# Two expert layers of a Trainium2 kernel: one selector product a layer in place of one a chunk, and the scaled h in PSUM

## Chip, cores and metric

The program runs on the 8 cores of one Trainium2 chip. Each core works alone, on two of the four 128-token tiles of one of four sequences. The metric is device time in us of the slowest core.

## What is computed

Two transformer layers on x of 4 x 512 x 256, each of an attention and a mixture of experts, in float32. The change is in the expert layers, cut to this:

```python
# layer 0: 8 experts, D = 256, F = 256, all 512 tokens of a sequence on each core
gate = jnp.einsum('btd,edf->betf', x, Wg)
up = jnp.einsum('btd,edf->betf', x, Wu)
h = jax.nn.silu(gate) * up
e_out = jnp.einsum('betf,efd->betd', h, Wd)
out = jnp.einsum('bte,betd->btd', weights, e_out)
# layer 1: 16 experts, F = 176, own 256 tokens; and a shared expert of 352 without a weight
h = silu(einsum('td,edh->teh', xf, w1)) * einsum('td,edh->teh', xf, w3)
y = einsum('teh,ehd,te->td', h, w2, cw)
z = silu(xf @ sw1) * (xf @ sw3) @ sw2
```

`weights` and `cw` are routing weights, one for each token and expert, zero for most.

## The kernel before

`experts` builds one expert layer for all engines. The hidden rows of all experts, side by side, are cut into chunks of 128 rows: 16 in layer 0 (n = 512 tokens), 25 in layer 1 (n = 256). Tokens run along the free dimension, so a chunk's gate and up products are [128 rows, n] tiles in PSUM, and a token's routing weight has to be multiplied into rows that lie on partitions.

A product of float32 precision is three matmuls (`mm3`, lines 71 to 73): hi x hi, hi x lo and lo x hi. Each weight chunk comes by DMA into a slot of `WeightStream`; ACT rounds it to `ring_hi` (line 158), POOL subtracts to get `ring_lo` (line 164).

A chunk goes so: PE `product` gate, then up (6 matmuls each); ACT `sil` = silu(gate) (line 663); DVE `gated`: `gat` = up x sil (line 732); DVE scaled: `h` = weight rows x gat (line 763); ACT `h_hi` = rounded h (line 681); DVE `low`: `h_lo` = h - h_hi (line 756); PE `down` (6 matmuls for two token tiles, 12 for four), which adds into the layer's output in PSUM. The weight rows come from `spread` (line 800): a matmul of a 0/1 table `sel` of the chunk with `wT`, the transposed routing weights in three bf16 parts, lays each row's weight out over the partitions, in one of two PSUM banks (6 and 7) in turn. In layer 0 two chunks belong to one expert and share a spread (8 of them); in layer 1 a chunk touches up to two experts and each has its own (25), the shared expert's rows getting a weight of one.

The engines run their own programs in the order written; only semaphores tie them. PE is `ahead` chunks (4 or 8) in front with gate and up products:

```python
        for c in range(chunks):
            if c + 2 < chunks:
                spread(c + 2)
            if 1 <= c < chunks - ahead:
                up(c + ahead)
            if c >= 1:
                down(c - 1)
```

In front of that loop stand the layer norm (`moments`, `normalised` on DVE, two halves of the tokens), the transposes of `xhat` (line 817), fillers that keep PE busy (`keep_clock`, line 80), the router's product (`routed`, `folded`), and the routing weights on DVE, which end in `wx` (line 750). POOL takes up a run of `ring_lo` when `wx` is there. At layer 0's beginning DVE also does the end of the attention before: `rest` (y_lo, line 428) and the residual adds (`added`, line 455), whose PSUM comes from PE's `projected`.

## Time and profile before

| | us |
|---|---|
| median of 3 runs | 255.83 (255.67 to 256.22) |
| profiled execution | 256.54 |
| its span, slowest core (5) | 254.2 (cores: 251.9 to 254.2) |
| first expert layer | about 41 to 121 |
| second expert layer | about 185 to 251 |

Times in the trace are us from the span's start. PE is TensorE, PEld its weight loads, DVE VectorE, ACT ScalarE, POOL GpSimd. L12 is line 12 of the kernel. Matmuls overlap in the records, so the distance from start to start is what one takes, not its duration. Of a stretch the granted clock is given as a share: 1.00 is 2.4 GHz, 0.50 is 1.2 GHz.

### The profile page before, as it was taken

To read this page: it belongs to the slowest core of one execution; us is meant where nothing else is said; L and a number is where in the kernel's file an instruction comes from. 1 tells how busy PE (TensorE), PEld (TensorE's weight loads), DVE (VectorE), ACT (ScalarE), POOL (GpSimd) and SP (SyncE) were. 2 spreads that over 40 slices of the span, in tenths; PEclk is the share of its full clock that TensorE was granted. 3 is DMA by queue.
4 is the path that set the end of the run, shared out by engine and by line. 5 is a ranking of instruction groups with operands and counts; after the bars stand their busy time and mean duration, and the time that the engine had idled before them with its cause. 6 is when DMAs were issued, how large, how long until landed. Compare 5 with 4: busy or idle time off the path is not lost.

```text
span 254.2 us, 4692 instructions; the slowest of 8 cores (251.9 to 254.2 us)
## 1 busy us (share of the span) xinstructions
PE 234.5 (92%) x1686; PEld 186.5 (73%) x1686; DVE 180.7 (71%) x443; ACT 127.2 (50%) x251; POOL 123.6 (49%) x137
## 2 busy tenths in 40 slices
PE   7598998799999999999899999989979989999994
PEld 2577865487787888889378545655738979999993
DVE  2879777667895758555868787882576989965472
ACT  2479963252435344437151357857425466666341
POOL 7318860202998444449600368205514079998200
PEclk9799999999999999999999999999999999999999
DMA  6999400970033241427600000000049405660001
GB/s 143 285 319 295 159 3 0 274 233 3 0 86 102 63 124 64 125 62 170 204 0 0 3 0 1 4 0 4 0 140 259 160 1 143 177 163 19 3 0 41
DMA packets 10166, 24.35 MB, mean 96 GB/s; under 512 B 1824, under 2 KB 3360, under 8 KB 10016
## 3 DMA queue, kind: packets, MB, share of 16 engines
q1 hardware_dynamic: 10144, 24.07, 32.5%
q8 instruction: 13, 0.21, 0.3%
q14 instruction: 9, 0.07, 0.1%
HBM read 23.80 MB, written 0.26 MB: 95 GB/s over the span
## 4 chain that ended last, share of the span: by engine, by line
PE 62%; DVE 20%; POOL 7%; ACT 5%; issue 3%; DMA 2%; SPq 0%; DVEq 0%; ACTq 0%
PE psum L71 14%; PE psum L72 13%; PE psum L73 13%; PE psum L80 3%; PE psum L1423 3%; POOL ring_lo L164 2%; PE psum L1461 2%; PE psum L1447 2%; DMA x<-in_x 2%; DVE psum L1272 2%; PE psum L527 2%; PE psum L800 2%; POOL l_w_lo L117 2%; DVE x_gat L732 1%; PE psum L1450 1%
## 5 line engine op out<-in xcount | busy, mean ns | idle before, releaser
L164 POOL TENSOR_TENSOR ring_lo<-ring_raw,ring_hi 128x128 fp32r<-128x128 f32 (+2 forms) x96 | 88.0, 950 | 59.7 <-ACT ring_hi L158 26.5
L71 PE MATMUL psum<-x_xT_hi,ring_hi 128*128 128x256 f32 (+1 forms) x166 | 56.8, 342 | 0.4 <-POOL ring_lo L164 0.4
L72 PE MATMUL psum<-x_xT_lo,ring_hi 128*128 128x256 f32 (+1 forms) x166 | 53.5, 323 | 0.0
L73 PE MATMUL psum<-x_xT_hi,ring_lo 128*128 128x256 f32 (+1 forms) x166 | 53.5, 322 | 0.0
L756 DVE TENSOR_TENSOR x_h_lo<-x_h,x_h_hi 128x256 fp32r<-128x256 f32 (+1 forms) x41 | 42.1, 1027 | 1.6 <-ACT x_h_hi L681 1.6
L663 ACT ACTIVATE x_sil<-psum 128x256 f32<-128x256 f32 (+1 forms) x41 | 18.9, 466 | 44.6 <-PE psum L73 44.5
L732 DVE TENSOR_TENSOR x_gat<-psum,x_sil 128x256 f32<-128x256 f32 (+1 forms) x41 | 21.5, 525 | 24.0 <-PE psum L73 23.3
L158 ACT ACTIVATE ring_hi<-ring_raw 128x768 fp32r<-128x768 f32 x41 | 33.6, 838 | 5.0 <-DMA ring_raw<-in_f 5.0
L71 PEld LDWEIGHTS psum<-x_xT_hi,ring_hi 128*128 128x128 f32 x166 | 31.5, 190 | 3.2 <-POOL ring_lo L164 0.7
L73 PEld LDWEIGHTS psum<-x_xT_hi,ring_lo 128*128 128x128 f32 x166 | 31.2, 188 | 2.8
L72 PEld LDWEIGHTS psum<-x_xT_lo,ring_hi 128*128 128x128 f32 x166 | 31.4, 189 | 2.3
L71 PE MATMUL psum<-ring_hi,x_h_hi 128*128 128x256 f32 x114 | 32.7, 287 | 0.0
L72 PE MATMUL psum<-ring_lo,x_h_hi 128*128 128x256 f32 x114 | 31.9, 279 | 0.0
L73 PE MATMUL psum<-ring_hi,x_h_lo 128*128 128x256 f32 x114 | 31.7, 278 | 0.0
L681 ACT ACTIVATE x_h_hi<-x_h 128x256 fp32r<-128x256 f32 (+1 forms) x41 | 20.3, 496 | 8.1 <-DVE x_h L763 4.7
L763 DVE TENSOR_TENSOR x_h<-psum,x_gat 128x256 f32<-128x256 f32 (+1 forms) x41 | 21.3, 519 | 3.2 <-PE psum L800 3.0
L80 PE MATMUL psum<-conb 128*128 128x512 bf16 (+1 forms) x85 | 21.6, 380 | 1.0 <-DVE x L775 0.8
L71 PEld LDWEIGHTS psum<-ring_hi,x_h_hi 128*128 128x128 f32 x114 | 21.5, 189 | 0.7 <-DVE x_h_lo L756 0.2
L72 PEld LDWEIGHTS psum<-ring_lo,x_h_hi 128*128 128x128 f32 x114 | 21.5, 188 | 0.5
L73 PEld LDWEIGHTS psum<-ring_hi,x_h_lo 128*128 128x128 f32 x114 | 21.4, 188 | 0.0
L1272 DVE CUSTOM_DVE_ANT_0 psum<-psum,conb 128x512 f32<-128x512 f32 (+1 forms) x32 | 17.3, 579 | 2.4 <-PE psum L1423 2.3
L1142 ACT ACTIVATE a_prob<-psum 128x512 f32<-128x512 f32 x24 | 14.2, 597 | 8.0 <-PE psum L1450 7.9
(307 smaller groups left out, 413.7 us busy)
## 6 DMA issues: line engine op xcount, KB each, us to landing
ring_raw<-in_f SPq DMA_DIRECT2D x41, 384.0 KB, 4.7
l_rope<-in_rope SPq DMA_DIRECT2D x1, 1092.5 KB, 10.7
e_sel<-in_sel SPq DMA_DIRECT2D x1, 800.0 KB, 12.8
l_w_raw<-in_w SPq DMA_DIRECT2D x1, 768.0 KB, 5.5
con<-in_con SPq DMA_DIRECT2D x1, 528.5 KB, 7.7
x<-in_x SPq DMA_DIRECT2D x2, 256.0 KB, 4.2
a_w_raw<-in_w SPq DMA_DIRECT2D x1, 512.0 KB, 7.5
e_sel<-in_sel SPq DMA_DIRECT2D x1, 512.0 KB, 8.4
```

Of the source, the lines that this page charges most:

```text
L71: pe.matmul(out, w_hi, x_hi, start=first, stop=False, skip_group_check=True)
L72: pe.matmul(out, w_hi, x_lo, start=False, stop=False, skip_group_check=True)
L73: return pe.matmul(out, w_lo, x_hi, start=False, stop=last, skip_group_check=True)
L80: pe.matmul(unread, left, right, start=True, stop=True, skip_group_check=True)
L158: act.activation(self.of(c).hi[:, :], self.of(c).raw[:, :], ACT.Copy).then_inc(self.s["high"], 1)
L164: last = pool.tensor_tensor(self.of(c).lo[:, part], self.of(c).raw[:, part], self.of(c).hi[:, part].bitcast(f32), ALU.subtract)
L663: act.activation(sil[c % DEEP][:, :], gate_at(c), ACT.Silu).then_inc(s["silu"], 1)
L681: act.activation(h_hi[c % HB][:, :], h[c % HB][:, :], ACT.Copy).then_inc(s["h_hi"], 1)
L732: dve.tensor_tensor(gat[c % NG][:, :], up_at(c), sil[c % DEEP][:, :], ALU.mult).then_inc(s["gated"], 1)
L756: dve.tensor_tensor(h_lo[c % HB][:, :], h[c % HB][:, :], h_hi[c % HB][:, :].bitcast(f32), ALU.subtract).then_inc(s["h_lo"], 1)
L763: dve.tensor_tensor(h[c % HB][:, :], bank(6 + spread_of[c] % 2)[:, 0:n], gat[c % NG][:, :], ALU.mult).then_inc(s["scaled"], 1)
L1272: last = dve.tensor_tensor_reduce(score, score, later, 1.0, -BIG, ALU.add, ALU.max, mx[:, slot, h:h + 1])
```

## The change

- **One spread a layer.** The host lays the hidden rows out anew: every chunk of 128 rows holds rows of every expert, 16 of each of 8 in layer 0, 8 of each of 16 in layer 1. So the weight rows are the same for all routed chunks. One matmul makes them in bank 6, and DVE reads them from there for every chunk. The tables `sel` shrink from 512 and 800 KB to 32 KB each. In layer 1 the last three chunks are the shared expert's and are not scaled: h is `gat` itself.
- **h in PSUM.** The scaled h goes to PSUM: bank 7 alone in layer 0 (HW = 1), banks 7 and 1 in turn in layer 1 (HW = 2), in place of three SBUF tiles. With one bank DVE does `low` of the chunk before first, then scaled.
- **Order.** At layer 0's beginning the first residual add goes ahead of the second `rest`, and the norm's small steps (`roots`) and the second half's `moments` go ahead of `xhat`; the six fillers before the second transposes become one. In layer 1 the gate product of chunk 8 goes ahead of the wait for `wx`.

```diff
@@ -445,8 +445,8 @@
         gated(1)
         rest(0)
         scaled(1)
+        added(dve, 0)
         rest(1)
-        added(dve, 0)
 
     def added(dve, f):
 
@@ -621,12 +621,10 @@
     at_fold = C_FOLD0 if n_exp == E0 else C_FOLD1
     fold = con[0:2 * n_exp, at_fold:at_fold + n_exp]
     logits = bank(6)[:, 0:tiles * n_exp]
-    spread_of = {}
-    spreads = []
-    for c in range(chunks):
-        if not (n_exp == E0 and c % (F0 // P)):
-            spreads.append(c)
-        spread_of[c] = len(spreads) - 1
+    routed_chunks = n_exp * (F0 if n_exp == E0 else F1) // P
+    weights = bank(6)[:, 0:n]
+    HW = 1 if n == T else 2
+    h = [bank(i)[:, 0:n] for i in (7, 1)[:HW]]
 
     def gpsimd(pool):
         pool.wait_ge(small_in, small_dmas)
@@ -643,6 +641,9 @@
+    by_half = HT > 1
+    h_of = lambda c: h[c % HW] if c < routed_chunks else gat[c % NG][:, :]
@@ -675,10 +676,13 @@
         act.wait_ge(s["wT_psum"], 1)
         act.activation(wT[:, :], bank(7)[0:WR, :].bitcast(bf16)[:, 0:n], ACT.Copy).then_inc(s["wT"], 1)
         for c in range(chunks):
-            act.wait_ge(s["scaled"], c + 1)
+            if c < routed_chunks:
+                act.wait_ge(s["scaled"], c + 1)
+            else:
+                act.wait_ge(s["gated"], c + 1)
             if c >= HB:
                 act.wait_ge(stream.s["used"], first_chunk + c - HB + 1)
-            act.activation(h_hi[c % HB][:, :], h[c % HB][:, :], ACT.Copy).then_inc(s["h_hi"], 1)
+            act.activation(h_hi[c % HB][:, :], h_of(c), ACT.Copy).then_inc(s["h_hi"], 1)
             if c in rounded:
                 stream.high(act, first_chunk + rounded[c])
@@ -699,12 +703,14 @@
             dve.wait_ge(s["moments"], f + 1)
             dve.tensor_scalar(ve[:, tiles_of(f)], mv[:, tiles_of(f), 1], EPS, None, ALU.add).then_inc(s["var_eps"], 1)
 
-        def normalised(f):
+        def roots(f):
             of_half = tiles_of(f)
             dve.wait_ge(s["rstd0"], f + 1)
             step(dve.scalar_tensor_tensor(n1[:, of_half], r0[:, of_half], -0.5, r0[:, of_half], ALU.mult, ALU.mult))
             step(dve.tensor_tensor(n2[:, of_half], n1[:, of_half], ve[:, of_half], ALU.mult))
             step(dve.scalar_tensor_tensor(rstd[:, of_half], n2[:, of_half], 1.5, r0[:, of_half], ALU.add, ALU.mult))
+        def normalised(f):
             for i in range(f * HT, (f + 1) * HT):
                 last = dve.tensor_scalar(xhat[:, i, :], x[:, i, :], mv[:, i, 0:1], rstd[:, i:i + 1], ALU.subtract, ALU.mult)
             last.then_inc(s["xhat"], 1)
@@ -714,15 +720,21 @@
             dve.tensor_tensor(xT_lo[:, :, of(f)], turned(f), xT_hi[:, :, of(f)].bitcast(f32), ALU.subtract).then_inc(s["xT_lo"], 1)
 
         moments(0)
-        add_second(dve, 1)
+        if by_half:
+            roots(0)
+            add_second(dve, 1)
+            moments(1)
+        else:
+            add_second(dve, 1)
+            roots(0)
         normalised(0)
-        moments(1)
+        if not by_half:
+            moments(1)
+        roots(1)
         normalised(1)
         rest(0)
         rest(1)
         step(dve.memset(wx[:, :, 3 * n_exp:], 0.0))
-        if n_exp == E1:
-            step(dve.memset(wx[:, :, 3 * E1:3 * E1 + 1], 1.0))
 
         def gated(c):
             dve.wait_ge(s["up_psum"], c + 1)
@@ -753,15 +765,18 @@
 
         def low(c):
             dve.wait_ge(s["h_hi"], c + 1)
-            dve.tensor_tensor(h_lo[c % HB][:, :], h[c % HB][:, :], h_hi[c % HB][:, :].bitcast(f32), ALU.subtract).then_inc(s["h_lo"], 1)
+            dve.tensor_tensor(h_lo[c % HB][:, :], h_of(c), h_hi[c % HB][:, :].bitcast(f32), ALU.subtract).then_inc(s["h_lo"], 1)
+        dve.wait_ge(s["spread_psum"], 1)
         for c in range(chunks):
-            dve.wait_ge(s["gated"], c + 1)
-            dve.wait_ge(s["spread_psum"], spread_of[c] + 1)
-            if c >= HB:
-                dve.wait_ge(s["h_lo"], c - HB + 1)
-            dve.tensor_tensor(h[c % HB][:, :], bank(6 + spread_of[c] % 2)[:, 0:n], gat[c % NG][:, :], ALU.mult).then_inc(s["scaled"], 1)
-            if c >= 1:
+            if c >= 1 and HW == 1:
+                low(c - 1)
+            if c < routed_chunks:
+                dve.wait_ge(s["gated"], c + 1)
+                if c >= HW:
+                    dve.wait_ge(s["h_lo"], c - HW + 1)
+                dve.tensor_tensor(h_of(c), weights, gat[c % NG][:, :], ALU.mult).then_inc(s["scaled"], 1)
+            if c >= 1 and HW > 1:
                 low(c - 1)
             if c + ahead - 1 < chunks:
                 gated(c + ahead - 1)
@@ -792,13 +807,6 @@
-        def spread(c):
-            if c in spreads:
-                m = spread_of[c]
-                if m >= 2:
-                    pe.wait_ge(s["scaled"], spreads[m - 1])
-                pe.matmul(bank(6 + m % 2)[:, 0:n], sel[:, c * P:(c + 1) * P], wT[:, :], start=True, stop=True).then_inc(s["spread_psum"], 1)
@@ -831,12 +839,14 @@
-        by_half = HT > 1
         pe.wait_ge(small_in, small_dmas)
         for f in range(2):
             for step in ("stats", "var_eps", "rstd0"):
                 pe.wait_ge(s[step], f + 1)
-                keep_clock(pe, bank(5), *spare)
+                if f == 0 or not by_half:
+                    keep_clock(pe, bank(5), *spare)
+            if f == 1 and by_half:
+                keep_clock(pe, bank(5), *spare, 1)
             transposed(f)
         pe.wait_ge(s["r_lo"], 1)
         pe.wait_ge(s["xT_lo"], 1)
@@ -850,18 +860,18 @@
         product(0, "up_psum")
         for c in range(1, ahead):
             up(c)
+        if not by_half:
+            product(ahead, "gate_psum")
         pe.wait_ge(s["wx"], 1)
         for i in range(tiles):
             last = pe.transpose(bank(7)[0:WR, :].bitcast(bf16)[:, i * P:(i + 1) * P], wx[:, i, :], conb[:, M_ID:M_ID + P])
         last.then_inc(s["wT_psum"], 1)
-        product(ahead, "gate_psum")
+        product(ahead, "gate_psum" if by_half else "up_psum")
         pe.wait_ge(s["wT"], 1)
-        spread(0)
-        spread(1)
-        product(ahead, "up_psum")
+        pe.matmul(weights, sel[:, :], wT[:, :], start=True, stop=True).then_inc(s["spread_psum"], 1)
+        if by_half:
+            product(ahead, "up_psum")
         for c in range(chunks):
-            if c + 2 < chunks:
-                spread(c + 2)
             if 1 <= c < chunks - ahead:
                 up(c + ahead)
             if c >= 1:
@@ -1824,12 +1827,21 @@
-    side = lambda w: w.transpose(1, 0, 2).reshape(D, -1)
-    host["f0"] = by_chunk(side(a["L0_ffn_Wg"]), side(a["L0_ffn_Wu"]), a["L0_ffn_Wd"].reshape(-1, D), CH0)
+    def side(w):
+        n_exp, _, f = w.shape
+        return w.reshape(n_exp, D, f * n_exp // P, P // n_exp).transpose(1, 2, 0, 3).reshape(D, n_exp * f)
+    def below(w):
+        n_exp, f, _ = w.shape
+        return w.reshape(n_exp, f * n_exp // P, P // n_exp, D).transpose(1, 0, 2, 3).reshape(n_exp * f, D)
+    host["f0"] = by_chunk(side(a["L0_ffn_Wg"]), side(a["L0_ffn_Wu"]), below(a["L0_ffn_Wd"]), CH0)
-                          pad(np.concatenate([a["L1_ffn_w2"].reshape(-1, D), a["L1_ffn_sw2"]], 0), n1, D), CH1)
+                          pad(np.concatenate([below(a["L1_ffn_w2"]), a["L1_ffn_sw2"]], 0), n1, D), CH1)
```

The order on the engines, at three places. DVE at the beginning of the first expert layer, before; a_y_lo is written by `rest`, x by `added`, x_st, x_mv and x_ve by `moments`, x_n and x_rstd are the small steps. The first row is the second `rest`:

```order
L428 TENSOR_TENSOR a_y_lo<-a_y,a_y_hi 128x2x256
L455 TENSOR_TENSOR x<-x,psum 128x512
L693 BN_STATS x_st<-x 128x6 x2
L697 BN_AGGR x_mv<-x_st 128x2 x2
L700 TENSOR_SCALAR x_ve<-x_mv 128x2
L455 TENSOR_TENSOR x<-x,psum 128x512
L705 SCALAR_TENSOR_TENSOR x_n<-x_r 128x2
L706 TENSOR_TENSOR x_n<-x_n,x_ve 128x2
L707 SCALAR_TENSOR_TENSOR x_rstd<-x_n,x_r 128x2
L709 TENSOR_SCALAR x_xhat<-x,x_mv,x_rstd 128x256 x2
```

The same place in the changed kernel, where the xhat of half 0 is the row behind the last one shown:

```order
L455 TENSOR_TENSOR x<-x,psum 128x512
L428 TENSOR_TENSOR a_y_lo<-a_y,a_y_hi 128x2x256
L697 BN_STATS x_st<-x 128x6 x2
L701 BN_AGGR x_mv<-x_st 128x2 x2
L704 TENSOR_SCALAR x_ve<-x_mv 128x2
L709 SCALAR_TENSOR_TENSOR x_n<-x_r 128x2
L710 TENSOR_TENSOR x_n<-x_n,x_ve 128x2
L711 SCALAR_TENSOR_TENSOR x_rstd<-x_n,x_r 128x2
L455 TENSOR_TENSOR x<-x,psum 128x512
L697 BN_STATS x_st<-x 128x6 x2
L701 BN_AGGR x_mv<-x_st 128x2 x2
L704 TENSOR_SCALAR x_ve<-x_mv 128x2
```

The add of half 0 has moved ahead of y_lo, and the second add and all moments of half 1 ahead of the xhat of half 0.

DVE at the first chunks of that layer, before (x_h is scaled's output, x_gat the gating product's):

```order
L763 TENSOR_TENSOR x_h<-psum,x_gat 128x512
L732 TENSOR_TENSOR x_gat<-psum,x_sil 128x512
L763 TENSOR_TENSOR x_h<-psum,x_gat 128x512
L756 TENSOR_TENSOR x_h_lo<-x_h,x_h_hi 128x512
L732 TENSOR_TENSOR x_gat<-psum,x_sil 128x512
L763 TENSOR_TENSOR x_h<-psum,x_gat 128x512
L756 TENSOR_TENSOR x_h_lo<-x_h,x_h_hi 128x512
```

The same in the changed kernel, where psum<-psum,x_gat is scaled:

```order
L778 TENSOR_TENSOR psum<-psum,x_gat 128x512
L744 TENSOR_TENSOR x_gat<-psum,x_sil 128x512
L768 TENSOR_TENSOR x_h_lo<-psum,x_h_hi 128x512
L778 TENSOR_TENSOR psum<-psum,x_gat 128x512
L744 TENSOR_TENSOR x_gat<-psum,x_sil 128x512
L768 TENSOR_TENSOR x_h_lo<-psum,x_h_hi 128x512
L778 TENSOR_TENSOR psum<-psum,x_gat 128x512
```

Each x_h_lo has moved ahead of the next chunk's scaled and reads h from PSUM.

PE in the second expert layer around the transposes of the routing weights (x_wx), before; ring_hi and ring_lo are weights, so three rows are half a gate or up product:

```order
L73 MATMUL psum<-x_xT_hi,ring_lo 128x256
L855 MATMUL psum<-conb,x_wx 128x128 x2
L71 MATMUL psum<-x_xT_hi,ring_hi 128x256
L72 MATMUL psum<-x_xT_lo,ring_hi 128x256
L73 MATMUL psum<-x_xT_hi,ring_lo 128x256
L71 MATMUL psum<-x_xT_hi,ring_hi 128x256
L72 MATMUL psum<-x_xT_lo,ring_hi 128x256
L73 MATMUL psum<-x_xT_hi,ring_lo 128x256
L800 MATMUL psum<-x_wT,e_sel 128x256 x2
```

The same in the changed kernel:

```order
L71 MATMUL psum<-x_xT_hi,ring_hi 128x256
L72 MATMUL psum<-x_xT_lo,ring_hi 128x256
L73 MATMUL psum<-x_xT_hi,ring_lo 128x256
L867 MATMUL psum<-conb,x_wx 128x128 x2
L71 MATMUL psum<-x_xT_hi,ring_hi 128x256
L72 MATMUL psum<-x_xT_lo,ring_hi 128x256
L73 MATMUL psum<-x_xT_hi,ring_lo 128x256
L71 MATMUL psum<-x_xT_hi,ring_hi 128x256
L72 MATMUL psum<-x_xT_lo,ring_hi 128x256
L73 MATMUL psum<-x_xT_hi,ring_lo 128x256
L871 MATMUL psum<-x_wT,e_sel 128x256
```

The first three rows of the changed kernel are the end of the gate product of chunk 8, which stood behind the transposes; its up product is behind them now, and one selector product (L871) stands for 25.

## Rows read from the trace of the kernel before

**Rows 1.** The page, part 1: busy us (share of the span) and instructions, by engine.

```profile
PE 234.5 (92%) x1686; PEld 186.5 (73%) x1686; DVE 180.7 (71%) x443; ACT 127.2 (50%) x251; POOL 123.6 (49%) x137
```

**Rows 2.** Table of stretches: length, busy us (instructions) of PE, PEld, DVE, ACT, POOL; clock; DMA.

```profile
62.00:79.50 17.50, 17.09 (x95) 13.86 (x93) 15.48 (x17) 7.55 (x12) 17.34 (x9) 1.00 0.15 45
79.50:113.00 33.50, 33.50 (x189) 28.98 (x190) 19.57 (x23) 14.61 (x23) 14.93 (x10) 1.00 0.32 95
...
210.00:245.00 35.00, 35.00 (x296) 34.11 (x295) 25.23 (x52) 19.70 (x44) 25.65 (x14) 1.00 0.35 92
```

**Rows 3.** Timeline of PE, chunk 8: start, us, instruction, in brackets idle time and releaser.

```profile
79.42 0.50 PE L71 MATMUL psum<-x_xT_hi,ring_hi 128*128 128x512 f32 x1 [0.41 <-POOL ring_lo L164]
79.75 0.39 PE L72 MATMUL psum<-x_xT_lo,ring_hi 128*128 128x512 f32 x1
79.98 0.40 PE L73 MATMUL psum<-x_xT_hi,ring_lo 128*128 128x512 f32 x1
```

**Rows 4.** Timelines of PE and POOL at the second layer's routing weights.

```profile
204.66 0.29 PE L855 MATMUL psum<-conb,x_wx 128*128 128x128 bf16 x2 [0.78 <-DVE x_wx L750]
...
207.08 0.28 PE L800 MATMUL psum<-x_wT,e_sel 128*128 128x256 bf16 x1 [0.31 <-DVE x_h L763]
...
204.69 1.83 POOL L164 TENSOR_TENSOR ring_lo<-ring_raw,ring_hi 128x768 fp32r<-128x768 f32 x1 [8.03 <-DVE x_wx L750]
```

**Rows 5.** Timeline of PE near 70 us, first expert layer.

```profile
69.87 0.28 PE L73 MATMUL psum<-ring_hi,x_h_lo 128*128 128x256 f32 x1
...
70.45 0.39 PE L72 MATMUL psum<-x_xT_lo,ring_hi 128*128 128x512 f32 x1
```

**Rows 6.** Timeline of PE in the second expert layer's loop.

```profile
238.52 0.28 PE L73 MATMUL psum<-ring_hi,x_h_lo 128*128 128x256 f32 x1
...
238.88 0.28 PE L72 MATMUL psum<-x_xT_lo,ring_hi 128*128 128x256 f32 x1
239.00 0.28 PE L73 MATMUL psum<-x_xT_hi,ring_lo 128*128 128x256 f32 x1
```

**Rows 7.** Timelines of POOL and DVE, first expert layer: work side by side and alone.

```profile
65.48 1.47 POOL L115 CAST l_w_hi<-l_w_raw 128x1536 fp32r<-128x1536 f32 x1
...
73.12 1.51 POOL L115 CAST l_wo_hi<-l_wo_raw 128x1024 fp32r<-128x1024 f32 x1
...
74.25 0.68 DVE L763 TENSOR_TENSOR x_h<-psum,x_gat 128x512 f32<-128x512 f32 x1
74.84 2.82 DVE L756 TENSOR_TENSOR x_h_lo<-x_h,x_h_hi 128x512 fp32r<-128x512 f32 x1
...
109.58 0.68 DVE L756 TENSOR_TENSOR x_h_lo<-x_h,x_h_hi 128x512 fp32r<-128x512 f32 x1
```

**Rows 8.** Timelines of DVE and PE at the first expert layer's beginning.

```profile
40.55 0.69 DVE L428 TENSOR_TENSOR a_y_lo<-a_y,a_y_hi 128x512 fp32r<-128x512 f32 x1 [0.70 <-ACT a_y_hi L317]
41.16 0.68 DVE L455 TENSOR_TENSOR x<-x,psum 128x512 f32<-128x512 f32 x1
...
47.18 0.73 DVE L709 TENSOR_SCALAR x_xhat<-x,x_mv,x_rstd 128x256 f32<-128x256 f32 x2
...
45.00 0.66 PE L817 MATMUL psum<-con,x_xhat 128*128 128x128 f32 x4 [0.71 <-DVE x_xhat L709]
```

**Rows 9.** PE at the start and a slice of 1 us: core 5, then core 2.

```profile
8.72 0.84 PE L467 MATMUL psum<-con,a_xhat 128*128 128x128 f32 x4 [2.25 <-DVE a_xhat L350]
...
10.00:11.00 1.00, 1.00 (x6) 1.00 (x7) 0.92 (x3) 0.19 (x1) 0.78 (x1) 0.50 1.02 335
...
8.53 1.39 PE L467 MATMUL psum<-con,a_xhat 128*128 128x128 f32 x8 [1.42 <-DMA con<-in_con]
...
10.00:11.00 1.00, 0.67 (x6) 0.51 (x5) 0.87 (x2) 0.88 (x2) 0.90 (x1) 1.00 0.77 246
```

**Rows 10.** Timelines of ACT in the first tail and of PE in the second.

```profile
116.97 0.85 ACT L158 ACTIVATE ring_hi<-ring_raw 128x768 fp32r<-128x768 f32 x1 [0.66 <-DMA ring_raw<-in_f]
117.72 0.62 ACT L681 ACTIVATE x_h_hi<-x_h 128x512 fp32r<-128x512 f32 x1
...
244.25 0.38 PE L71 MATMUL psum<-ring_hi,x_h_hi 128*128 128x256 f32 x1
```

More of the change, by code:

```diff
@@ L612, in experts @@
     DEEP = 2 * T // n
-    sil, h = ([sb(f"{k}{i}", [P, n]) for i in range(m)] for k, m in (("sil", DEEP), ("h", HB)))
+    sil = [sb(f"sil{i}", [P, n]) for i in range(DEEP)]
     gat = [sb(f"gat{i}", [P, n]) for i in range(NG)]
@@ L1769, in host_constants @@
     conb[:, M_ID:M_ID + P] = np.eye(P)
[L1770 to L1780 removed]
+    sel0, sel1 = np.zeros((WR, P), np.float32), np.zeros((WR, P), np.float32)
+    for sel, e_n in ((sel0, E0), (sel1, E1)):
+        for part in range(3):
+            sel[part * e_n + p // (P // e_n), p] = 1.0
     tie = np.zeros((P, E0 * E0 + E1 * E1 + G1 * G1), np.float32)
```

15 lines of the change are left out of this document (2 added, 13 removed).

## The prediction

> **What bounds the kernel now.** I read the page first: PE is busy for 92% of the span [rows 1]. Such an average hides the stages, so the next view is the table of stretches. In the first expert layer PE is busy for 17.09 of 17.50 us, then for all of 33.50 us; in the second, for all of 35.00 us [rows 2]. In those stretches an instruction taken from PE should come off the span one for one, as long as what feeds PE keeps up.
>
> Three places of each expert layer are not PE's own. The first is its beginning, where DVE works through the layer norm and PE idles. The second is where PE meets POOL, which makes the low halves of the weights: PE waits 0.41 us for it at 79.42 [rows 3]; in the second layer it waits 0.78 us for DVE's routing weights and 0.31 us for a selector bank [rows 4]. The third is the tail, where only down products are left and each chunk's h must be ready.
>
> **The selector matmuls (spread).** The first layer has 8 of 512 columns, and 7 go. Around one of them the last matmul of a down product starts at 69.87 and the second of the next up product at 70.45, 0.58 us later [rows 5]. Without a selector they would be 0.12 us (a step of 256 columns, 239.00 - 238.88, [rows 6]) plus 0.23 us (a step of 512 columns, 79.98 - 79.75, [rows 3]) apart. So a selector costs 0.23 us. Three of the seven stand before the wait at 79.42 (those of chunks 2, 4 and 6), three between there and the last up product, one in the tail. Both groups of three are where PE is full: 0.7 + 0.7 us.
>
> The second layer has 25 of 256 columns, and 24 go. There the same two starts are 238.52 and 238.88, 0.36 us apart against 0.24 without [rows 6]: 0.12 to 0.13 us each. The selectors of chunks 4 to 18, 15 of them, stand between up products: 2.0 us. Six more are in the tail.
>
> **The wait on POOL at chunk 8.** POOL starts on these low halves when the routing weights are there, and works without a pause up to chunk 8. If the layer starts 0.6 us earlier (below) and PE has three selectors less, PE asks for chunk 8 at 79.0 - 0.6 - 0.7 = 77.7. POOL, only started earlier, would be there at 79.4 - 0.6 = 78.8, and PE would wait 1.1 us. But POOL gets faster too. While DVE subtracts h_hi from an h in SBUF, one of the two stands still: the subtraction takes 0.68 us alone and 2.82 us beside POOL, and POOL's cast of 1024 columns, begun beside one, takes 1.51 us, as long as one of 1536 columns begun beside none (1.47) [rows 7]. So that cast lost about 0.5 us. Four subtractions get in POOL's way here; the relief is between 0 (if an h in PSUM doesn't free it) and 4 x 0.6 = 2.4 us. DVE's product with one operand in PSUM takes 0.68 us in the very stretch where the subtraction takes 2.82 [rows 7], and the changed subtraction is of that kind. So I take more than 1.1, and PE doesn't wait: another 0.4 us gained.
>
> The Trainium skill, SBUF — State Buffer, Who interferes with whom, says that a DVE instruction with two SBUF inputs contends with POOL's reads and one with a single SBUF input does not. By that rule too the wait would be gone.
>
> DVE writing h to PSUM and reading it back is shown by no row of this form. Bounds from the nearest: a subtraction with both inputs in SBUF takes 0.68 us, a product with one in PSUM 0.68 us [rows 7]. I take no change, within 0.1 us each way; in the loops three such instructions are 2.0 us of DVE in 4.2 us of PE, and it would show in the tails only.
>
> Against this change the same skill, VectorE: DVE Perf Modes, The TRN2 errata, puts a fixed 120 cycles on a PSUM source and 58 on an SBUF source: an estimated 65 ns more for each subtraction, 0.2 us in the first layer's tail. The rows show no such difference.
>
> **The beginning of the first expert layer.** DVE is the chain. Now it idles 0.70 us for y_hi, y_lo goes at 40.55, the first residual add at 41.16, and the second half's xhat at 47.18 [rows 8]. In the changed order the add is ahead of y_lo. Its PSUM is complete (that projection ended before 40), so 0.6 us of work moves into the idle time and y_lo starts as before. The statistics start at 41.2. From there I add up the durations of now in the new order: rstd of half 0 done at 43.5, second add 44.1, statistics of half 1 45.4, xhat of half 0 46.1, and xhat of half 1 starts at 46.6. That is 0.6 us before 47.18. The first transposes move from 45.00 to 46.1, which costs nothing, since the routing waits for both halves. **Gain 0.6 us.**
>
> **The clock.** This reordering has a price. PE's fillers after the first half end near 44.2 as now, but the first transposes come at 46.1: PE idles for 1.9 us in place of 0.71 [rows 8], and of the six fillers behind them one is left. At the kernel's start the cores had such gaps. Core 5 idled 2.25 us, had short transposes behind it, fell to a granted clock of 0.50 (1.2 GHz) and stood there for three of the 1 us slices; core 2 idled 1.42 us and stayed at 1.00 [rows 9]. Of the eight cores the two with the shortest gaps kept the clock; those with 1.5 us and more lost it. 1.9 us is among the losers, and the slowest core sets the time. At half clock 3.4 us would cost 1.7 us where PE is full, and less while DVE and ACT still set the pace. Bounds: 0 (no core falls) and 2.0. **I take 1.4 us lost.**
>
> **The second layer's start.** The gate product of chunk 8 now stands before the wait for the routing weights, so PE's idle 0.78 us is filled. But up(9) needs POOL's next low half, which starts with the same routing weights, at 204.69, for 1.83 us [rows 4]. So up(9) can't start before 206.6; now it does at 207.2, behind the selector at 207.08. Gain 0.6 us, and PE waits about 1.0 us for POOL there: that stall takes the place of the two removed. h_lo of chunk 0 is ready by 207.4 and down(0) begins at 208.0, so DVE isn't late.
>
> **The tails.** First layer: one bank for h makes scaled, h_hi, h_lo and the next scaled strictly serial: 0.68 + 0.62 + 0.68 us [rows 7, 10] and 0.1 of handing over, 2.1 us a chunk against 1.4 us of down product (12 steps of 0.117). Counted from the last up product, h_lo of chunks 13, 14 and 15 is ready at 3.5, 5.6 and 7.7 us; PE wants them at 4.2, 5.6 and 7.0. So PE stalls 0.7 us at the last chunk and the tail takes 9.15 us, against 6 x 1.4 + 0.23 = 8.65 now: **0.5 us lost**, one selector less counted in. In the loop the serial chain is hidden behind 4.2 us of PE. Second layer: h_lo of chunk 17 stands behind the last gating product and the next scaled; PE waits for it now, at 244.25 [rows 10], so the two selectors ahead of it buy nothing. The four behind save 0.5 us.
>
> **Left at nothing.** The 1.2 MB less of selector tables: before 60 us ACT never waited for a weight chunk's DMA. The removed memset of ones: DVE waits for the exponential right behind it.
>
> **The sum**, against the profiled execution's 256.54 us (span 254.2): beginning -0.6, selectors of the first layer -1.4, its wait on POOL -0.4, its tail +0.5, second start -0.6, its loop -2.0, its tail -0.5: -5.0 us. With the clock's +1.4: -3.6 us. The profiled execution is 0.7 us above the median of 255.83; from that median I forecast 255.83 - 3.6 = 252.2 us. What is under 0.2% (0.5 us) can't be told from no change.
>
> **The rivals.** *The clock holds.* For it: the transposes fall in between, and a gap of 1.42 us did no harm. Then -5.0: 250.8 us.
>
> *The subtraction still collides with POOL.* Against it: the product at 0.68 us. Then PE waits 1.1 us at chunk 8 and some 0.3 us for h_lo at the second layer's start: -2.2, 253.6 us.
>
> *Slower.* The single h bank couples the engines in the first layer's loop. ACT runs h_hi, a weight rounding (0.85, once 0.66 behind a DMA [rows 10]) and a silu of 0.60 in order. If scaled, h_hi, rounding, silu, gating and h_lo became one serial ring of 0.68 + 0.62 + 0.66 + 0.85 + 0.60 + 0.68 + 0.68 = 4.8 us, each of the 11 chunks in the loop would cost 0.6 us more than PE's 4.2: +6.6 - 3.6, so 258.8 us. The ring has to exceed 4.5 us to eat the gain. Against it: h_lo of a chunk is due more than a whole chunk of PE after its scaled, so rounding and silu aren't in the ring.
>
> **How the numbers follow.** Forecast (the clock falls once) 0.50; the clock holds 0.30; still colliding 0.08; slower 0.04; a remainder of 0.08 for starts and tails that give back 2 us more than I count (about 254). The range reaches down to 250.2 (the clock holds and the first tail costs nothing) and up to 253.7 (still colliding, or the clock at +2.0 and each start worth 0.5 less). Faster: all but the ring and half of the remainder, 0.92; within 0.2% 0.04; slower 0.04.
>
> **What the changed profile would show.** Chunk pitches of 4.2 us in the first layer without a longer one every other chunk, and 2.1 in the second; h_lo at 0.7 and 0.4 us throughout; no wait on ring_lo near 78, a wait of about 1 us on it at up(9); PE waiting about 0.7 us for the last h_lo of the first layer; a granted clock of 0.5 between 46 and 51 on some core. I am wrong if the clock stays at 1.00 (then near 250.8), if PE waits for h_lo inside a loop, or if PE's steps get longer as its gaps go.

## The result and the profile after

The changed kernel takes 251.77 us (median of 4 runs, 251.28 to 252.16) against 255.93 us for the kernel before (4 runs), a ratio of 0.983 with a 95% interval of 0.981 to 0.985. The forecast was 252.2 us. The profiled execution took 252.16 us; its cores:

```profile
core 0: 249.8 us, clock 0.986
core 1: 250.0 us, clock 0.983
core 2: 248.1 us, clock 0.997
core 3: 248.4 us, clock 0.997
core 4: 248.6 us, clock 0.992
core 5: 249.8 us, clock 0.984
core 6: 247.7 us, clock 1.000
core 7: 248.0 us, clock 0.997
```

This view is the first to read here, because the three cores of the lowest clock are the three that set the time. The others are 1.2 to 2.3 us shorter. Two mean clocks come back below as classes: 0.991 to 0.993, where the clock fell once (core 4 between 8 and 16 us), and 0.984 to 0.986, where it fell a second time between 46 and 54 us (cores 0, 1 and 5). On the chips of the first ten experiments whole dies often ran at a mean clock of 0.96 or less, so that only cores above 0.97 are counted below, spans "at full clock" are those of cores at 0.999 or 1.000, and kernels are compared by these and by stretches between fixed events.

The busy line of the page, which answers to [rows 1]: DVE has lost 20 us, POOL 6, PE 4.

```profile
PE 230.7 (92%) x1650; PEld 185.0 (74%) x1650; DVE 160.8 (64%) x439; ACT 126.5 (51%) x251; POOL 117.6 (47%) x137
```

**The loops.** The table of stretches of core 6, both loops as in [rows 2] (columns as there):

```profile
76.50:110.00 33.50, 33.50 (x194) 29.13 (x193) 15.81 (x25) 14.52 (x23) 14.61 (x12) 1.00 0.30 95
203.00:238.00 35.00, 34.69 (x294) 34.49 (x294) 19.32 (x54) 21.83 (x50) 27.35 (x16) 1.00 0.29 92
```

PE is still full; the 0.31 us missing in the second lie at its two ends (the wait at 203.10 below, and 0.24 us for h_lo at 238.02). That agrees with each selector taken out coming off the span. DVE fell from 19.57 to 15.81 us in the first.

**POOL beside the subtraction.** POOL, then DVE, on core 6, to set beside [rows 7]:

```profile
70.66 1.05 POOL L115 CAST l_wo_hi<-l_wo_raw 128x1024 fp32r<-128x1024 f32 x1
...
71.69 0.68 DVE L768 TENSOR_TENSOR x_h_lo<-psum,x_h_hi 128x512 fp32r<-128x512 f32 x1
72.48 0.70 DVE L778 TENSOR_TENSOR psum<-psum,x_gat 128x512 f32<-128x512 f32 x1
```

The subtraction that took 2.82 us takes 0.68, and the cast it meets 1.05 in place of 1.51. No wait for ring_lo is left at chunk 8.

**The first tail.** DVE and PE of core 6 at the last chunks:

```profile
113.81 0.69 DVE L768 TENSOR_TENSOR x_h_lo<-psum,x_h_hi 128x512 fp32r<-128x512 f32 x1 [0.66 <-ACT x_h_hi L685]
114.60 0.70 DVE L778 TENSOR_TENSOR psum<-psum,x_gat 128x512 f32<-128x512 f32 x1
115.97 0.69 DVE L768 TENSOR_TENSOR x_h_lo<-psum,x_h_hi 128x512 fp32r<-128x512 f32 x1 [0.67 <-ACT x_h_hi L685]
...
114.18 0.27 PE L73 MATMUL psum<-ring_hi,x_h_lo 128*128 128x256 f32 x1
114.55 0.39 PE L71 MATMUL psum<-ring_hi,x_h_hi 128*128 128x256 f32 x1
...
116.71 0.38 PE L71 MATMUL psum<-ring_hi,x_h_hi 128*128 128x256 f32 x1 [0.49 <-DVE x_h_lo L768]
```

From one h_lo to the next are 115.97 - 113.81 = 2.16 us. The bracket names one wait of 0.49 us. The other one has no bracket, but the starts show it: the matmul at 114.55 comes 0.37 us behind the one at 114.18, where a step is 0.12, and takes 0.39 us where its neighbours take 0.28.

**The second layer's start** on core 6, POOL and PE, to set beside [rows 4]:

```profile
201.23 3.62 POOL L164 TENSOR_TENSOR ring_lo<-ring_raw,ring_hi 128x768 fp32r<-128x768 f32 x2 [8.03 <-DVE x_wx L762]
...
203.10 0.38 PE L71 MATMUL psum<-x_xT_hi,ring_hi 128*128 128x256 f32 x1 [0.73 <-POOL ring_lo L164]
```

**The clock** in slices of 1 us on core 1 (the third number from the end of a row is the granted clock), and the idle time of PE just ahead:

```profile
45.76 0.66 PE L825 MATMUL psum<-con,x_xhat 128*128 128x128 f32 x4 [1.86 <-DVE x_xhat L715]
```

```profile
47.00:48.00 1.00, 1.00 (x5) 0.73 (x6) 0.69 (x1) 0.05 (x1) 0.98 (x1) 0.57 0.98 395
48.00:49.00 1.00, 1.00 (x7) 0.79 (x6) 0.31 (x1) 0.60 (x1) 0.84 (x1) 0.50 1.08 352
49.00:50.00 1.00, 1.00 (x6) 0.94 (x6) 0.77 (x3) 0.00 (x0) 0.00 (x0) 0.50 0.94 279
50.00:51.00 1.00, 1.00 (x9) 0.81 (x7) 0.00 (x0) 0.07 (x1) 0.00 (x0) 0.73 1.33 332
```

It fell on cores 0, 1 and 5 and held on the other five, though all eight idled 1.85 or 1.86 us there.

**Stage by stage.** Each column is the time between two events on one core of a profiled execution, in us, at full clock from 16 us on, but for the changed kernel's core 1 between 47 and 51. y_lo: start of attention's last subtraction; xhat: start of the second half's; wx: POOL released by the routing weights; up: recorded end of the last up product; add: VectorE's addition of the layer (the last one in the second layer).

```
                        y_lo-xhat xhat-wx  wx-up  up-add add-wx  wx-up  up-add
                                  (layer 1)               (layer 2)
before          core 5      6.63    14.72  50.64    8.74  83.41  37.90    7.99
changed         core 6      6.03    14.73  48.62    9.64  82.74  35.14    8.08
changed         core 1      6.03    15.90  48.62    9.64  82.77  35.23    8.07
3  begin only   core 0      6.02    14.75  50.64    8.74  83.42  37.62    8.09
2  h in SBUF    core 6      6.03    14.72  49.98    8.53  83.65  35.88    7.60
4  gate back    core 6      6.04    14.72  48.64    9.64  82.71  35.21    8.07
5  free banks   core 7      6.02    14.74  48.63    8.51  82.79  35.20    8.07
6  four places  core 0      6.02    14.73  48.63    9.65  82.72  35.19    7.61
7  POOL early   core 0      6.03    14.74  48.62    9.64  83.08  34.54    8.08
11 all together core 3      6.03    14.74  48.61    8.82  83.02  34.66    7.61
```

Stretches repeat from core to core and from chip to chip within 0.1 us (the loop of the second layer in the kernel of experiment 3 within 0.3), which spans don't. Spans at full clock: before 252.5 us (70 cores, mean), changed 247.6 (8 cores in the runs of the result and of experiment 12): 4.9 us less. The time fell by only 4.2.

### The profile page after: what moved, and what is told of

Same layout as the page of the kernel before. It is cut to its first block, busy times and chain, and to the rows that moved or that the text cites. A ratio compares the mean times of both kernels' runs of the same rounds, so it can differ in the third digit from the quotient of the medians.

```text
span 250.0 us, 4614 instructions; the slowest of 8 cores (247.7 to 250.0 us)
## 1 busy us (share of the span) xinstructions
PE 230.7 (92%) x1650; PEld 185.0 (74%) x1650; DVE 160.8 (64%) x439; ACT 126.5 (51%) x251; POOL 117.6 (47%) x137
## 4 chain that ended last, share of the span: by engine, by line
PE 71%; DVE 16%; ACT 5%; issue 3%; DMA 2%; POOL 1%; SPq 1%; DVEq 0%; ACTq 0%
PE psum L71 17%; PE psum L73 16%; PE psum L72 16%; PE psum L80 4%; PE psum L1433 3%; DMA con<-in_con 2%; PE psum L1471 2%; PE psum L1457 2%; DVE psum L1282 2%; PE psum L527 2%; DVE x_h_lo L768 1%; PE psum L1460 1%; DVE psum L778 1%; ACT a_q_stack L1140 1%; DVE x_xhat L715 1%
## 5 line engine op out<-in xcount | busy, mean ns | idle before, releaser
L164 POOL TENSOR_TENSOR ring_lo<-ring_raw,ring_hi 128x128 fp32r<-128x128 f32 (+2 forms) x96 | 83.1, 899 | 61.5 <-ACT ring_hi L158 27.8
L71 PE MATMUL psum<-x_xT_hi,ring_hi 128*128 128x256 f32 (+1 forms) x166 | 54.6, 329 | 0.8 <-POOL ring_lo L164 0.7
L778 DVE TENSOR_TENSOR psum<-psum,x_gat 128x256 f32<-128x256 f32 (+1 forms) x38 | 20.5, 540 | 4.8 <-PE psum L871 2.9
L685 ACT ACTIVATE x_h_hi<-psum 128x256 fp32r<-128x256 f32 (+1 forms) x38 | 18.0, 474 | 10.2 <-DVE psum L778 10.2
L768 DVE TENSOR_TENSOR x_h_lo<-psum,x_h_hi 128x256 fp32r<-128x256 f32 (+1 forms) x38 | 20.1, 529 | 2.4 <-ACT x_h_hi L685 2.0
L80 PE MATMUL psum<-conb 128*128 128x512 bf16 x80 | 20.2, 379 | 0.8 <-DVE x L790 0.8
```

The source lines that it names most:

```text
L71: pe.matmul(out, w_hi, x_hi, start=first, stop=False, skip_group_check=True)
L80: pe.matmul(unread, left, right, start=True, stop=True, skip_group_check=True)
L164: last = pool.tensor_tensor(self.of(c).lo[:, part], self.of(c).raw[:, part], self.of(c).hi[:, part].bitcast(f32), ALU.subtract)
L685: act.activation(h_hi[c % HB][:, :], h_of(c), ACT.Copy).then_inc(s["h_hi"], 1)
L768: dve.tensor_tensor(h_lo[c % HB][:, :], h_of(c), h_hi[c % HB][:, :].bitcast(f32), ALU.subtract).then_inc(s["h_lo"], 1)
L778: dve.tensor_tensor(h_of(c), weights, gat[c % NG][:, :], ALU.mult).then_inc(s["scaled"], 1)
```

## The experiments

**1. Filler matmuls in the idle stretch.**

```
-                keep_clock(pe, bank(5), *spare, 1)
+                keep_clock(pe, bank(5), *spare, 8 if f == 0 else 1)
```

> The changed kernel with eight matmuls more that keep TensorE busy (and whose result nothing reads) between the first half's rsqrt and the first half's transposes, where TensorE waited 1.86 us on the profiled core 1 and the granted clock then stood at 0.50 from 48 to 50 us on cores 0, 1 and 5. Each takes 0.21 us, so they end at about 45.6, before the 45.76 at which the transposes started. Theory (the idle stretch lets the clock fall, and the fall is what makes three cores 1.5 to 2 us longer): no core shows a granted clock under 0.9 between 46 and 52 us, the slowest core comes down to the span of the undisturbed ones, 248 to 248.5, and the time to 250.3 to 250.8, 2.1% under the kernel before. Rival (the clock falls for another reason, or what it costs is hidden before the routing weights are ready): the clock still falls on some cores, or it holds and the time stays at 251.8.

Core 5, whose clock had fallen in the changed kernel, with fourteen fillers in a row and no bracket before the transposes; then its slices:

```profile
42.76 3.19 PE L80 MATMUL psum<-conb 128*128 128x512 bf16 x14
...
46.09 0.66 PE L825 MATMUL psum<-con,x_xhat 128*128 128x128 f32 x4
```

```profile
47.00:48.00 1.00, 0.66 (x4) 0.42 (x4) 0.85 (x2) 0.38 (x1) 0.65 (x1) 1.00 1.08 369
48.00:49.00 1.00, 0.75 (x7) 0.71 (x8) 0.46 (x2) 0.60 (x1) 1.00 (x1) 1.00 1.09 281
```

None of the four counted cores fell there. The span at full clock is 247.4 us (13 cores), no other than without fillers (247.6), as expected: they only keep a core among those at full clock. The slowest counted core had 249.0 us, not the 248.5 expected, because cores that had lost the clock at the kernel's start (8 to 16 us) are still 1.2 us longer. The forecast time could not be read on this chip. Over all profiled executions the count is: with the long idle stretch (the changed kernel and experiments 2 to 7 and 12) 15 of 34 counted cores fell between 46 and 54 us, with the eight fillers (1 and 8 to 11) 0 of 24. Where it fell, the next stretch took 15.7 to 16.2 us in place of 14.73: 1.0 to 1.5 us.

**2. h back in SBUF.**

```
-    h = [bank(i)[:, 0:n] for i in (7, 1)[:HW]]
+    HW = HB
+    h = [sb(f"h{i}", [P, n])[:, :] for i in range(HB)]
```

> The changed kernel with the scaled values h in three SBUF buffers again and the subtraction behind the next product, as before; one selector matmul a stage, the beginning and everything else as changed. Theory (h in PSUM gives 0.4 us at chunk 8 of the first layer and about 0.5 us in the second tail, and costs 0.5 us at the end of the first layer's loop): subtractions that read SBUF on both sides take 2.8 us beside GpSimd again, GpSimd's casts of 768 elements wide are 0.4 us longer where they meet, TensorE waits 0.7 to 1.0 us again for ring_lo at chunk 8, the wait of 0.49 us for h_lo at the last chunks of the first layer is gone, and the time is 251.8 to 252.6, within 0.3% of the changed kernel. Rival (h in PSUM is most of the gain): 253.5 or more. Second rival (it costs more than it gives): under 251.4.

Full clock: 248.8 us (14 cores), 1.1 us over the changed kernel, between theory (0.8 at most) and rival (1.7 or more). DVE, then PE at chunk 8, on core 6:

```profile
72.51 2.81 DVE L769 TENSOR_TENSOR x_h_lo<-x_h,x_h_hi 128x512 fp32r<-128x512 f32 x1
...
77.06 0.50 PE L71 MATMUL psum<-x_xT_hi,ring_hi 128*128 128x512 f32 x1 [1.07 <-POOL ring_lo L164]
```

Three selectors less and a wait of 1.07 us in place of 0.4: chunk 8 starts 17.51 us after wx here and 17.52 before (79.42 - 61.90). Without h in PSUM the first three selectors would have bought nothing. The table gives the rest: h in PSUM is worth 1.36 us in the first layer's loop and costs 1.11 in its tail, gives 0.9 in attention and 0.7 in the second loop, and costs 0.5 in the second tail: 1.4 us by these stretches. The 0.9 in attention I had not looked for. It lies in its first three microseconds; DVE and POOL there in this kernel:

```profile
119.86 0.46 DVE L1213 TENSOR_SCALAR a_ve<-a_mv 128x2 f32<-128x2 f32 x1
120.23 0.50 DVE L1214 TENSOR_SCALAR a_ve<-a_mv 128x2 f32<-128x2 f32 x1
...
115.64 6.29 POOL L164 TENSOR_TENSOR ring_lo<-ring_raw,ring_hi 128x128 fp32r<-128x128 f32 x14
```

and in the changed one:

```profile
120.28 0.17 DVE L1212 TENSOR_SCALAR a_ve<-a_mv 128x2 f32<-128x2 f32 x1
...
115.78 4.20 POOL L164 TENSOR_TENSOR ring_lo<-ring_raw,ring_hi 128x128 fp32r<-128x128 f32 x10
```

POOL's narrow pieces run until 121.9 in the first and stop at 120.0 in the second, and DVE's smallest operations cost two to three times as much while they last.

Of the 0.7 us in the second loop PE shows 0.43 as a wait for the first h_lo. The changed kernel doesn't have it, and its first subtraction there takes 0.41 us, not 1.72. DVE, then PE in this kernel:

```profile
203.89 1.72 DVE L769 TENSOR_TENSOR x_h_lo<-x_h,x_h_hi 128x256 fp32r<-128x256 f32 x1
...
205.67 0.39 PE L71 MATMUL psum<-ring_hi,x_h_hi 128*128 128x256 f32 x1 [0.43 <-DVE x_h_lo L769]
```

**3. The beginning alone**, added to the kernel before: the calls of roots, add_second and moments, and the one filler, as in the change's diff.

```
+        if by_half:
+            roots(0)
+            add_second(dve, 1)
+            moments(1)
```

> The kernel before with only the new order at the beginning of each layer of experts: VectorE's root, the addition of the second half and its statistics ahead of the first half's xhat, the addition ahead of the last subtraction of attention, and one filler matmul in place of six. Theory: the second half's xhat comes 0.6 us sooner after the last attention result, the granted clock falls to 0.50 for about 3 us on some cores after the first transposes, which costs 1.4 us there, and the time of the slowest core is 256.0 to 257.0, that is 0 to 0.4% over the kernel before. Rival (the clock's fall costs nothing, or does not come without the rest of the change): 255.2 to 255.4, 0.2% under it.

The xhat of the second half comes 6.02 us after y_lo in place of 6.63, and nothing else in the row moves by more than the scatter named above. Full clock: 251.8 us (9 cores) against 252.5. The clock fell between 46 and 54 us on two of the four counted cores (0.79 as mean of those 8 us) and on none of the eight of the kernel before, so the fall comes with this part of the change alone. What the time of the slowest core would be stayed unknown: counted ones reach 255.6 us.

**4. The gate product behind the routing weights again.**

```
-        if not by_half:
-            product(ahead, "gate_psum")
         pe.wait_ge(s["wx"], 1)
```

> The changed kernel with the two products of the ninth chunk put back where they stood in the second layer of experts: both after the wait for the routing weights, the gate product between the transposes and the selector matmul, the up product behind it. TensorE then waits 0.7 us more for the routing weights and 0.7 us less afterwards. Theory (the start of the second loop hangs on GpSimd, which begins its first cast when the routing weights are done and ends it 1.82 us later): up of the next chunk starts at the same 1.9 us after the routing weights, TensorE's wait of 0.73 us for ring_lo there is gone, and the time is the changed kernel's within 0.1%. Rival (TensorE's own work is what bounds this place): 0.7 us slower, 252.5.

The table's row of experiment 4 is the changed kernel's, and full clock is 247.6 us (4 cores). PE waits for the routing weights:

```profile
201.02 0.28 PE L865 MATMUL psum<-conb,x_wx 128*128 128x128 bf16 x2 [0.78 <-DVE x_wx L762]
```

and no longer for ring_lo. The move fills one wait and opens another of the same size; by itself it brings nothing.

**5. Free banks for h in the first tail.**

```
+    free_from = chunks - ahead + 1 if HW == 1 else chunks
+    h_of = lambda c: bank(2 + c - free_from)[:, 0:n] if c >= free_from else ...
```

> The changed kernel with the h of the last three chunks of the first layer in the PSUM banks of gate and up products that nobody uses any more, each product ahead of the subtraction before it. On cores at full clock the stretch from the last up matmul to VectorE's addition was 9.64 us in the changed kernel, 8.53 us with h in SBUF and 8.74 us in the kernel before. Theory (the single bank makes the chain product, rounding, subtraction serial, 2.16 us a chunk, and TensorE stands 1.1 us in all): the stretch is 8.5 to 8.7 us and no wait for h_lo is left at the last chunk. The addition then meets GpSimd's narrow casts, which had just ended in the changed kernel, so that 0.3 to 0.6 us of it is lost again at the start of attention; the span at full clock goes from 247.6 to 246.6 to 247.2. Rival (what TensorE gains here is all given back, since attention starts by something else than the addition): 247.5 to 247.7. Second rival (the place of h has nothing to do with it): the stretch stays at 9.6.

The stretch falls from 9.64 to 8.51 us, as with SBUF. DVE of core 7 does product and subtraction in turn with no idle time:

```profile
111.02 0.68 DVE L769 TENSOR_TENSOR x_h_lo<-psum,x_h_hi 128x512 fp32r<-128x512 f32 x1
111.62 0.69 DVE L779 TENSOR_TENSOR psum<-psum,x_gat 128x512 f32<-128x512 f32 x1
```

The expected give-back in attention did not come (82.79). POOL of this core, then of core 6 in experiment 2, where h is in SBUF and the tail as long (8.53):

```profile
110.31 10.09 POOL L164 TENSOR_TENSOR ring_lo<-ring_raw,ring_hi 128x128 fp32r<-128x128 f32 x24 [0.41 <-ACT ring_hi L158]
```

```profile
110.09 11.85 POOL L164 TENSOR_TENSOR ring_lo<-ring_raw,ring_hi 128x128 fp32r<-128x128 f32 x24 [0.36 <-ACT ring_hi L158]
```

Both start 8.0 us ahead of VectorE's addition (118.29 and 118.06), and the same 24 pieces take 10.09 us with h in PSUM and 11.85 with h in SBUF. Full clock 246.45, but from 2 cores only.

**6. Four places for h in the second layer.**

```
+    if n < T:
+        HW = 4
+        h = [bank(i)[:, at:at + n] for at in (0, n) for i in (7, 1)]
```

> The changed kernel with four places for h in the second layer, the halves of banks 7 and 1, in place of one in each; the first layer is as changed. In the second tail the changed kernel's VectorE works at 0.86 us a chunk (0.42 product, 0.41 subtraction, 0.11 between the end of a subtraction and the product that takes over its bank), against 0.67 us with h in three SBUF buffers, and TensorE needs 0.70. Theory (the wait for the bank is what costs): the stretch from the last up matmul to the last addition goes from 8.07 to 7.60 us, as with SBUF, and the loop ahead of it stays at 35.2 us from the routing weights; the span at full clock falls by 0.4 to 0.5 us. Rival (PSUM itself is slow, by its port or by two engines in one bank, the halves above all): 8.1 us or more.

The tail takes 7.61 us. DVE of core 0 repeats its product every 0.66 us, where the changed kernel needed 0.86:

```profile
237.12 0.42 DVE L781 TENSOR_TENSOR psum<-psum,x_gat 128x256 f32<-128x256 f32 x1
...
237.78 0.42 DVE L781 TENSOR_TENSOR psum<-psum,x_gat 128x256 f32<-128x256 f32 x1
...
238.45 0.42 DVE L781 TENSOR_TENSOR psum<-psum,x_gat 128x256 f32<-128x256 f32 x1
```

```profile
238.07 0.43 DVE L778 TENSOR_TENSOR psum<-psum,x_gat 128x256 f32<-128x256 f32 x1
...
238.93 0.43 DVE L778 TENSOR_TENSOR psum<-psum,x_gat 128x256 f32<-128x256 f32 x1
```

(the first block is this kernel, the second the changed one on core 6). So it was the wait for the bank, not PSUM.

**7. POOL's next chunk ahead of the routing weights.**

```
                 stream.low(pool, CH0 + RING, 6)
+                stream.low(pool, CH0 + RING + 1, 6)
                 pool.wait_ge(experts1["routed"], 1)
```

> The changed kernel with GpSimd's subtraction for the tenth chunk of the second layer (ring_lo) done ahead of the routing weights, in six pieces, instead of behind them. TensorE waited 0.73 us for it in the changed kernel. Theory (that wait is real time, since the products behind it are what the loop is made of): the wait is gone, and the stretch from the routing weights to the last up matmul falls from 35.2 to 34.5 us; but the pieces meet VectorE's routing arithmetic, which reads SBUF on both sides, so the routing weights come up to 0.5 us later: 0 to 0.7 us less in all. Rival (GpSimd's next casts are late anyway, so the wait only moves to the chunk behind): the stretch stays at 35.2 us with a new wait for ring_lo later in the loop.

The loop falls by 0.60 us, the wait for ring_lo is gone, and the routing weights come 0.34 us later: 0.26 us in all, within what theory allowed. Full clock 246.95 us from 2 cores.

**8. Experiments 1, 5 and 6 together.**

> The changed kernel with three edits together: the eight matmuls more that keep TensorE busy ahead of the first transposes, the free PSUM banks for h in the first layer's last three chunks, and four places for h in the second layer. Theory (the three act at different places and add): span at full clock 246.2 to 246.8 against 247.6, no core in the class of granted clock 0.984, and 249.2 to 249.8 us as time where no die is disturbed, 2.4 to 2.6% under the kernel before. Rival (gains are given back at the next meeting of GpSimd and VectorE): no better than the filler matmuls alone, 247.5 at full clock.

Full clock 246.0 us (15 cores), 1.6 under the changed kernel. In one of its five executions all eight cores are counted ones, and it took 249.71 us. None of its 22 counted cores was in the class of 0.984.

**9 and 10. POOL's chunk added, then a filler at the very start.**

```
         keep_clock(pe, bank(7), at[0][:, 0, :], at[0][:, 0:4, :], 3)
+        keep_clock(pe, bank(7)[:, 0:2 * P], at[0][:, 0, :], at[0][:, 0:2, :], 1)
```

> The three edits of the last combination (filler matmuls ahead of the first transposes, free PSUM banks for h in the first layer's last three chunks, four places for h in the second layer) and with them the tenth chunk's subtraction on GpSimd ahead of the routing weights. Theory (the last is worth 0.60 us in the loop less 0.3 us that VectorE's routing arithmetic loses beside it, as when it was alone): span at full clock 245.6 to 245.9 against 246.0 without it, 2.5 to 2.7% under the kernel before. Rival (the loop with four places for h takes the gain elsewhere): 246.0, no change.

> The same with one filler matmul call of 256 columns more at the very start, ahead of the wait for the identity matrix, where TensorE stood 1.0 to 1.7 us and the clock of some cores then fell to 0.50 for some 3 us. It takes about 0.85 us and ends near 7.6, before the identity has landed on most cores. Theory (the same mechanism as ahead of the first transposes of the experts): the class of clock 0.991 to 0.993, which is 1.2 us longer, becomes rare, and the slowest core of an undisturbed execution goes from 247.4 to about 246.5. Rival (the first transposes and the waits behind them, not this one, let the clock fall): the class stays as frequent as it was, about one core in three.

Without the starting filler full clock is 245.7 us (17 cores, 95% interval of the mean 0.25 either way) and with it 245.9 (20 cores, 0.2): against experiment 8's 246.0 (0.3) that can't be told from no change. The stretches of experiment 9 (83.1 and 34.67, against 82.85 and 35.18 in experiment 8) say 0.25 us gained. The starting filler did what was expected: 25 of 26 counted cores had a mean clock of 0.996 or more, against 22 of 38 without. By the window of 8 to 16 us in all profiled executions, 29 of 54 counted cores fell without it and 0 of 12 with it (experiments 10 and 11). Three of experiment 9's 38 cores were in the class of 0.985, in executions without a profile, so the long stretch's fillers may not hold every time.

**11 and 12. The last version and the changed kernel once more, on one chip, where all cores are counted.**

> The last combination once more, on whatever chip comes, beside the changed kernel and the kernel before. Theory: span at full clock 245.8, nine cores in ten there, and about 249.5 us or less as time of an execution in which no die is disturbed. Rival (25 of 26 cores at full clock was that chip's luck): the class of 0.991 to 0.993 is back at one core in three.

> The changed kernel itself once more, so that its cores are counted on the same chip: span at full clock 247.6, and one undisturbed core in five in the class of clock 0.984 to 0.986, which the kernels with filler matmuls ahead of the first transposes showed in 3 of 98. Rival (the class has to do with the chip and the hour, not with the idle stretch): it is as rare here as there.

All edits of experiment 10 together: 249.35 us (4 runs, 248.70 to 249.49), ratio to before 0.973, interval 0.971 to 0.974. The changed kernel: 252.52 us (6 runs), ratio 0.985, interval 0.983 to 0.987. The cores of the two profiled executions, first the last version, then the changed kernel:

```profile
core 0: 245.2 us, clock 1.000
core 1: 245.9 us, clock 0.998
...
core 5: 247.1 us, clock 0.989
core 6: 247.0 us, clock 0.991
```

```profile
core 0: 250.3 us, clock 0.985
core 1: 248.0 us, clock 1.000
...
core 6: 250.1 us, clock 0.980
core 7: 250.1 us, clock 0.978
```

Here the mean clock says less than I expected of it: 16 of the last version's 32 cores read 0.989 to 0.995, 14 of them cores 4 to 7, whose clock in the profiled execution fell once more between 190 and 240 us (mean 0.97 to 0.98), in both kernels. It cost little: 246.3 us for five cores at 0.992, against 245.9. The slices at the two places say more: in the changed kernel 6 of 8 cores fell between 46 and 54 us and 5 of 8 between 8 and 16, in the last version none of 8 at either. So the changed kernel's falls at the idle stretch are at least as frequent here as in the first result (3 of 8), but the one in five that I expected by the mean clock can't be checked. The 3 of 98 named there is 3 of 116 by the cores counted in experiments 1 and 8 to 10. Between the two kernels lie 3.2 us of time and 1.8 at full clock (247.7 to 245.9); the other 1.4 goes with the clock, whose falls at both places are gone.

## Why the prediction came out as it did

The forecast of 252.2 us lies 0.4 above the measured 251.8 (-3.6 forecast, -4.2 measured), and most steps came as told, but four terms of the sum missed: both tails, attention and the size of the clock's. Their errors have opposite signs, so the total came closer than its terms; that is luck. By its own steps, from the table:

- **Beginning, -0.6**: -0.60 (6.63 to 6.03), and alone too (experiment 3).
- **First layer's selectors in the loop and POOL's wait at chunk 8, -1.4 and -0.4** (six selectors; the seventh is in the tail's term): -1.8 forecast, -2.02 in the stretch. The reasoning on POOL held in detail: with the subtraction in SBUF PE would have waited 1.1 us; experiment 2 measured 1.07. By the Trainium skill, SBUF — State Buffer, Who interferes with whom, DVE with one operand in SBUF leaves POOL alone, and the traces agree: 1.05 against 1.51 us for the cast, 0.68 against 2.82 for the subtraction.
- **First tail, +0.5**: missed, +0.90. The step that failed was the stall: PE stood 1.1 us in all, not 0.7. The ring takes 0.70 + 0.60 + 0.69 us and 0.17 of hand-overs, 2.16 us a chunk where the prediction added up 2.08, and that step comes three times over. Each of the two restarts of PE costs 0.1 us beside its wait. Together these are the 0.4 us missing.
- **Attention, nothing**: missed, -0.67. POOL's narrow pieces for the second layer had covered the first small operations of attention; they went on for 3.9 us from the addition's start with h in SBUF, and go on for 1.5 now (2.1 in experiment 5, where the addition is early again). It is h in PSUM that speeds POOL up: experiments 2 and 5 start it alike, and the same 24 pieces take 11.85 and 10.09 us. In the changed kernel they take 2.56 + 7.55 with 0.48 us between, and the addition comes 1.1 us later besides. It gave back most of the tail's loss. The prediction never looked behind the layer's end. Experiment 5 shows that the loss in the tail can be had back and this gain kept.
- **Second start, -0.6**: up of the next chunk starts 1.90 us after the routing weights are there (204.66 to 207.18, that is 2.52 us, before): -0.6. The wait was 0.73 us where 1.0 was forecast, and it is POOL's, as experiments 4 and 7 show from both sides.
- **Second loop, -2.0**: -2.8 for start and loop together (-2.5 against experiment 3), so about -2.0. But experiments 2 and 3 split this otherwise than I had: without h in PSUM start and loop together would have given 1.7 to 2.0. PE would have waited 0.43 us for the first h_lo, where the prediction's colliding rival had 0.3.
- **Second tail, -0.5**: missed, about 0 (7.99 before and 8.09 in experiment 3, 8.08 after). The selectors did come off, since with h in SBUF it takes 7.60 us. But two banks make DVE wait 0.11 us a chunk for the one it has just read, and at 0.86 us a chunk it became slower than PE's 0.70. I had looked for that ring in the first layer only.
- **The clock, +1.4**: it fell at the idle stretch, on 3 of 8 cores, and cost 1.0 to 1.5 us where it did. But the term is mis-sized, since it went into the time of the slowest core at full price: only 0.7 us of the time is the clock's (4.9 us at full clock, 4.2 measured). The kernel before had slow cores too, for the fall at the start: its slowest core had 254.2 us, 1.7 over its full clock, the changed kernel's 250.0, 2.4 over its own. And the length of the gap, by which the prediction sorted the cores, doesn't decide alone: all eight idled 1.85 or 1.86 us, and five kept the clock. The rival that the clock holds would have been 250.8. No run has the fillers alone with all cores counted; with them, and the other edits of experiment 11, 249.35 was measured.

The sum at full clock, -5.0 forecast and -4.9 measured, is right in total by errors that cancel: +0.4 and +0.5 in the tails, -0.67 in attention, and up to -0.2 in a loop. As for the Trainium skill's 120 against 58 cycles for a PSUM source (VectorE: DVE Perf Modes, The TRN2 errata), an estimated 65 ns by its figures: the subtraction of 512 columns takes 0.68 to 0.69 us from PSUM and 0.68 from SBUF, so the rows do not show it. The slower rival, a ring through silu and rounding inside the loop, never came up: PE is full there.

## What to carry to other kernels

Before a buffer count is cut, compute the ring (write, read, release, and one hand-over each) at the place where the consumer is fastest, the tail, in every layer, not only where the loop covers it; buffers that other work has finished with are there for the tail. When work is taken off one engine at a place where another paces it, the gain appears only if that other one gets faster too: count both together. After moving work so that TensorE idles longer, look at the granted clock of every core, and put fillers into the stretch.
